# Rows for the experts that carry a weight and a place per expert, and a rewritten masked stage

## The chip, the cores and the metric

One core of one Trainium2 chip runs the whole kernel. The metric is device microseconds of one execution; less is better.

## The reference, cut to what matters

The input is 32 batches of 64 tokens with 256 values each, 2048 tokens in all, and a context of the same shape. Two layers follow each other; each is an attention to the context and a mixture of experts, and each adds its result to `x`.

```python
x = x + L0_attention(layernorm(x), ctx, Wq, Wk, Wv, Wo)       # 8 heads, over channels
x = x + L0_ffn(layernorm(x), gate_w, w1, b1, w2, b2, w3, b3, sw1, sb1, sw2, sb2, sw3, sb3)
x = x + L1_attention(layernorm(x), ctx, mask)                  # masked, one head
x = x + L1_ffn(layernorm(x), gate_w, wg, wu, wd, sg, su, sd)

# L0_ffn: 16 experts, 2 per token, 176 hidden values, shared expert of 352
probs = softmax(x @ gate_w.T); topw, topi = top_k(probs, 2)
cw[token, topi] = topw
y = sum over e of cw[:, e] * ((silu(x @ W1e.T + B1e) * (x @ W3e.T + B3e)) @ W2e.T + B2e)
# L1_ffn: 32 experts, 6 per token, 96 hidden values, shared expert of 192
topw, topi = top_k(sigmoid(x @ gate_w), 6); topw = topw / (sum(topw) + 1e-20)
# L1_attention: softmax over 64 context rows where the mask holds; 0 where it holds nowhere
```

## The kernel before, in words

The 2048 tokens are 16 tiles of 128 (`NT`), one token per partition; `m.x` keeps all of them in SBUF through the whole run. `program` (L134) runs six stages, each ended by `m.phase.end()`, a barrier of all engines: `setup`; `attend_heads`, the first attention with the routing and the shared expert of layer 0; `experts` of layer 0; `attend_masked`, the same for layer 1; `experts` of layer 1; `finish`.

Within a stage each engine runs its own program, and only semaphores tie them. `pipeline` (L82) writes the order: a step of an engine takes work of several tiles at different distances (tile t of the attention, t-1, t-3 and t-4 of the routing), the first and last steps are written out, and the rest is a hardware loop whose body holds two steps in the attention stages and eight in `experts` (`RING`).

**Routing.** For each tile PE computes the logits, DVE takes the eight largest (L481) and their indices (L489), makes a one-hot row per choice (L497), sums them to `chosen` (L505), and PE counts by two bf16 matmuls (L524, L525) how many tokens chose each expert before. From this come the slot of each choice in its expert's list and the weight. The row of a choice is 258 words: 256 inputs, the place of the result, the weight (`ROW`). ACT copies the normed input into one row per choice (L619: two in layer 0, six in layer 1, two buffers), DVE writes place and weight (L563, L612), and POOL sends each choice by an indirect DMA of 128 rows to the lists in DRAM (L630). At the end DVE and PE make tables (L656 to L695): for every row tile of the lists its expert and its first row. In the heads stage PE also turns the weights (L639) and adds the experts' output bias by a matmul of 17 rows (L789), twice per tile, into the sum of the shared expert (L791). POOL computes the inverse standard deviation of the norms (L363) and queries less attended (L998).

**Experts.** 48 row tiles in layer 0 (32 full, 16 ends) and 128 in layer 1 (96 and 32). Before a round of eight `table_values` (L105) loads the experts' numbers from the tables into registers of the engine that needs them: PE in both layers, DVE only in layer 0 for the input bias (L1295). SP loads the rows (L1176) into a ring of eight and, for the first 16 or 32 tiles, writes zero rows behind each list's end (L1186). Per tile PE transposes the rows (L1210), multiplies by gate and up weights (L1217), transposes the hidden values (L1224) and multiplies down (L1231). DVE copies the transposed hidden values (L1312), keeps the place (L1307), scales by the weight in layer 1 (L1318; ACT does it in layer 0) and multiplies gate by up (L1301). POOL sends the results to their places (L1350).

**Finish.** SP loads six results per token, 768 KB a tile, into two buffers; DVE adds them in four operations (L1710 to L1716); ACT stores.

Of the kernel before, what the change touches and what calls it, by code (L numbers as in the profile page):

```python
# [31 lines left out]
DEST = D  # L32
WEIGHT = D + 1
ROW = D + 2
# [3 lines left out]
TABLE_STEPS = 11  # L38


class Layer:


    def __init__(self, n, experts, top, f, fchunk, bias, shared, fs):
        self.n, self.experts, self.top, self.f, self.fchunk = n, experts, top, f, fchunk
        self.bias = bias
        self.shared, self.fs = shared, fs
        self.full = TOKENS * top // P
        self.tiles = self.full + experts
        self.zero_row = experts * LIST  # L50
        self.list_rows = self.zero_row + P
        self.out_rows = TOKENS * top
# [81 lines left out]
def program(nc, a, out):  # L134
    ctx = ExitStack()
    with ctx:
# [20 lines left out]
        m.b2 = sb("b2", [17, D])  # L157
        m.mask8 = sb("mask8", [P, NT, S], U8)
# [6 lines left out]
        m.iota_e = [sb("iota_e0", [P, 2, 16]), sb("iota_e1", [P, 6, 32])]  # L165
        m.bias_in = None
        m.list0 = [sb("list0_0", [P, 16]), sb("list0_1", [P, 32])]
        m.dest = [sb("dest0", [P, NT, 2], I32), sb("dest1", [P, NT, 6], I32)]
        m.zrow = [sb("zrow0", [P, ROW]), sb("zrow1", [P, ROW])]
# [5 lines left out]
        m.lists = [nc.dram_tensor(f"lists{l.n}", (l.list_rows, ROW), F32, kind="Internal").ap() for l in LAYERS]  # L175
# [14 lines left out]
        attend_masked(nc, m, a)  # L190
        m.phase.end()
        experts(nc, m, LAYERS[1])
        m.phase.end()
        finish(nc, m, out)


def small_loads(m, a):

    l = LAYERS[0]
    loads = [(m.gate[0][:, :, :], a["gate0"].rearrange("(c p) e -> p c e", p=P)), (m.b2[:, :], a["b2aug"]),  # L200
# [7 lines left out]
    for h in range(2):  # L208
        loads.append((m.mask8[64 * h:64 * h + 64, :, :], a["mask"].rearrange("(t h) s -> h t s", h=2)[h:h + 1, :, :].to_broadcast([64, NT, S])))
# [23 lines left out]
def setup(nc, m, a):  # L233

    ctx = ExitStack()
    with ctx:
# [5 lines left out]
        it = ctx.enter_context(nc.sbuf_tensor("iota_tmp", [P, 6 * 32 + 1], I32))  # L242
        with nc.Block() as block:
# [17 lines left out]
            def _(pool):  # L261
# [9 lines left out]
                for l in LAYERS:  # L271
                    g.iota(m.zrow[l.n][:, DEST:DEST + 1].bitcast(I32), pattern=[[1, 1]], base=l.out_rows,
                           channel_multiplier=1).then_inc(s_zrow, 1)
# [9 lines left out]
                then(g.iota(it[:, 192:193], pattern=[[1, 1]], base=0, channel_multiplier=1))  # L283
                then(g.tensor_copy(m.iota_p[:, :], it[:, 192:193]))
                for l in LAYERS:
                    k, e = l.top, l.experts

                    g.iota(m.dest[l.n][:, :, :], pattern=[[P * k, NT], [1, k]], base=0, channel_multiplier=k)

                    numbers = it[:, 0:k * e].rearrange("p (k e) -> p k e", k=k)  # L290
                    then(g.iota(numbers, pattern=[[0, k], [1, e]], base=0, channel_multiplier=0))
                    g.tensor_copy(m.iota_e[l.n][:, :, :], numbers)
                    then(g.tensor_scalar(m.list0[l.n][:, :], numbers[:, 0, :], float(LIST), 0.0, ALU.mult, ALU.add))

            @block.vector
            def _(dve):
                v = nc.vector
                v.memset(m.w_att[:, :, :], 0.0).then_inc(s_zero, 1)
                for l in LAYERS:
                    v.memset(m.zrow[l.n][:, 0:D], 0.0)  # L300
                    v.memset(m.zrow[l.n][:, WEIGHT:ROW], 0.0).then_inc(s_zrow, 1)
                v.memset(m.tab[:, :, :], 0)

# [5 lines left out]
class Norms:  # L309

    def __init__(self, nc, ctx, m, name, h_lag):
# [5 lines left out]
        self.out = [sb("queries", [D]), sb("input", [D])]  # L320
# [4 lines left out]
    def tile(self, u, j, side):  # L325

        return tile_of(u, j, 1 if side == Q else -self.h_lag)[0:2]

    def sides(self, u, j):
        return [side for side in (Q, H) if exists(self.tile(u, j, side)[0], NT)]  # L330


def norm_stats(nc, dve, m, n, u, j, side, x):

    hold(dve, m)
    nc.vector.bn_stats(n.stats[:, j % 2, side, :], x).then_inc(n.s_stats[side], 1)


def norm_mean(nc, dve, m, n, u, j):

    for side in n.sides(u, j):
        dve.wait_ge(n.s_stats[side], n.tile(u, j, side)[0] + 1)
        hold(dve, m)
        nc.vector.bn_aggr(n.mv[:, j % 2, side, :], n.stats[:, j % 2, side, :]).then_inc(n.s_mv[side], 1)


def norm_var(nc, dve, m, n, u, j):

    for side in n.sides(u, j):
        dve.wait_ge(n.s_mv[side], n.tile(u, j, side)[0] + 1)  # L350
    if n.sides(u, j):
        nc.vector.tensor_scalar(n.var[:, j % 2, :], n.mv[:, j % 2, :, 1], EPS, None, ALU.add).then_inc(n.s_var, 1)  # L352


def norm_rstd(nc, pool, m, n, u, j):

    i = u * 2 + j
    if not n.sides(u, j):
        return
    for side in n.sides(u, j):  # L360
        wait_reuse(pool, n.s_out[side], n.tile(u, j, side)[0], 2)
    pool.wait_ge(n.s_var, i + 2)
    nc.gpsimd.tensor_tensor(n.rstd[:, j % 2, :], n.var[:, j % 2, :], m.mhalf[:, :], ALU.pow).then_inc(n.s_rstd, 1)  # L363


def norm_shift(nc, dve, m, n, u, j):

    if n.sides(u, j):
        dve.wait_ge(n.s_rstd, u * 2 + j + 2)
        nc.vector.scalar_tensor_tensor(n.shift[:, j % 2, :], n.mv[:, j % 2, :, 0], -1.0, n.rstd[:, j % 2, :],  # L370
# [3 lines left out]
def norm_apply(nc, act, m, n, u, j, side, x, readers):  # L374

    t, b = n.tile(u, j, side)
    act.wait_ge(n.s_shift, u * 2 + j + 2)
# [1383 lines left out]
```

## Time and profile before

| | us |
|---|---|
| median of 3 runs | 820.34 (815.02 to 821.33) |
| the profiled execution | 819.96 |
| its span | 818.1 |
| PE busy (weight loads) | 618.4 (519.5) |
| DVE, ACT, POOL busy | 457.8, 342.4, 344.4 |
| DMA moved | 114.31 MB |

The span goes from the first to the last instruction that the profile records; the execution's own time holds 1.86 us more. Each engine's busy time is summed over stages with different limits, so the shares over the whole span say little; the stages are read one by one, by windows between their borders at 6.8, 224.2, 367.8, 546.9 and 761.4 us. In a timeline, the bracket behind an instruction is the time its engine stood idle before it and what ended that; an instruction without one followed at once.

### The profile page before, as it was taken

To read this page: it belongs to the slowest core of one execution; us is meant where nothing else is said; L and a number is where in the kernel's file an instruction comes from. 1 tells how busy PE (TensorE), PEld (TensorE's weight loads), DVE (VectorE), ACT (ScalarE), POOL (GpSimd) and SP (SyncE) were. 2 spreads that over 40 slices of the span, in tenths; PEclk is the share of its full clock that TensorE was granted. 3 is DMA by queue.
4 is the path that set the end of the run, shared out by engine and by line. 5 is a ranking of instruction groups with operands and counts; after the bars stand their busy time and mean duration, and the time that the engine had idled before them with its cause. 6 is when DMAs were issued, how large, how long until landed. Compare 5 with 4: busy or idle time off the path is not lost. (4 is left out here: it accounts for less than half of the span.)

```text
span 818.1 us, 18520 instructions
## 1 busy us (share of the span) xinstructions
PE 618.4 (76%) x3914; PEld 519.5 (63%) x3915; DVE 457.8 (56%) x1943; ACT 342.4 (42%) x1012; POOL 344.4 (42%) x385
## 2 busy tenths in 40 slices
PE   2799999997489999952777777729899999997000
PEld 1578888876367777732666666617788888986000
DVE  1576666664234444425767866425566666665465
ACT  2677777752034343423555555204333333332000
POOL 4133333331013333331477777713566666657000
PEclk9999999997589999985677978659999999999555
DMA  6533333500054222206567663227765554343696
GB/s 164 159 105 101 97 102 100 200 34 20 13 163 132 97 89 56 63 24 195 176 212 226 220 217 130 101 63 212 220 209 177 167 167 142 100 117 96 225 298 201
DMA packets 81675, 114.31 MB, mean 140 GB/s; under 512 B 16413, under 2 KB 67420, under 8 KB 81506
## 3 DMA queue, kind: packets, MB, share of 16 engines
q1 hardware_dynamic: 64450, 77.75, 33.2%
q0 software_dynamic: 14592, 33.73, 11.2%
q10 hardware_dynamic: 2592, 2.36, 0.8%
q8 instruction: 15, 0.25, 0.1%
q14 instruction: 26, 0.21, 0.1%
HBM read 71.39 MB, written 48.68 MB: 147 GB/s over the span
## 5 line engine op out<-in xcount | busy, mean ns | idle before, releaser
L1350 POOL DMA_INDIRECT results<-moe_y,moe_result_places x176 | 172.4, 979 | 204.6 <-DVE moe_result_places L1307 56.8
L630 POOL DMA_INDIRECT lists<-route_rows,route_slot x128 | 126.0, 984 | 116.1 <-DVE route_slot L557 56.9
L1217 PE MATMUL bank<-w_in,moe_rowsT 128*128 x704 | 171.7, 366 | 0.0
L1217 PEld LDWEIGHTS bank<-w_in,moe_rowsT 128*128 128x128 f32 x704 | 128.1, 192 | 19.7 <-issue 0.5
L1231 PE MATMUL banks<-w_out,moe_hiddenT 96*128 (+1 forms) x448 | 128.3, 385 | 6.5 <-DVE moe_hiddenT L1312 6.3
L737 PE MATMUL banks<-route_hT,sw_in 128*96 128x128 f32 (+1 forms) x640 | 93.5, 311 | 12.4 <-DVE x_all L800 12.4
L737 PEld LDWEIGHTS banks<-route_hT,sw_in 128*96 128x96 f32 (+1 forms) x640 | 86.7, 203 | 15.6 <-issue 15.6
L1210 PE MATMUL bank<-ident,moe_rows 128*128 128x128 f32 x352 | 70.2, 282 | 28.6 <-DMA moe_rows<-lists 22.2
L1257 ACT ACTIVATE moe_rowsT<-bank 128x256 f32<-128x256 f32 x176 | 66.7, 379 | 53.0 <-PE bank L1210 51.7
L1210 PEld LDWEIGHTS bank<-ident,moe_rows 128*128 128x128 f32 x352 | 48.5, 144 | 51.0 <-DMA moe_rows<-lists 25.6
L1231 PEld LDWEIGHTS banks<-w_out,moe_hiddenT 96*128 96x128 f32 (+1 forms) x448 | 71.2, 190 | 14.7 <-issue 11.7
L1267 ACT ACTIVATE moe_silu<-bank 128x96 f32<-128x96 f32 x128 | 32.0, 250 | 105.9 <-PE bank L1217 105.9
L1301 DVE TENSOR_TENSOR moe_hidden<-bank,moe_silu 128x96 f32<-128x96 f32 x128 | 33.0, 258 | 73.9 <-ACT moe_silu L1267 65.9
L1312 DVE COPY moe_hiddenT<-bank 96x128 f32<-96x128 f32 (+1 forms) x176 | 55.6, 316 | 21.6 <-PE bank L1224 20.2
L1318 DVE TENSOR_SCALAR moe_y<-banks,moe_rows 128x256 f32<-128x256 f32 x128 | 61.6, 481 | 5.9 <-PE banks L1231 5.4
L791 PE MATMUL banks<-sw_out,shared_hidden 128*128 128x128 f32 (+1 forms) x320 | 56.0, 322 | 3.2 <-DVE shared_hidden L776 3.2
L1224 PE MATMUL bank<-ident,moe_hidden 128*96 128x128 f32 (+1 forms) x224 | 53.5, 274 | 0.5 <-DVE moe_hidden L1301 0.4
L791 PEld LDWEIGHTS banks<-sw_out,shared_hidden 128*128 128x128 f32 (+1 forms) x320 | 46.3, 219 | 7.8 <-DVE shared_hidden L776 3.6
L363 POOL TENSOR_TENSOR norm_rstd<-norm_var_eps,mhalf 128x2 f32<-128x2 f32 x37 | 26.6, 718 | 54.0 <-DVE norm_var_eps L352 44.3
L1295 DVE TENSOR_TENSOR moe_gate_up<-bank,bias_in 128x352 f32<-128x352 f32 x48 | 25.1, 524 | 43.1 <-PE bank L1217 43.0
L1267 ACT ACTIVATE moe_silu<-moe_gate_up 128x176 f32<-128x176 f32 x48 | 16.8, 349 | 73.1 <-DVE moe_gate_up L1295 73.1
L619 ACT ACTIVATE route_rows<-norm_input 128x512 f32<-128x512 f32 (+1 forms) x32 | 33.7, 1053 | 31.7 <-DMA lists<-route_rows,route_slot 31.7
(176 smaller groups left out, 1002.5 us busy)
## 6 DMA issues: line engine op xcount, KB each, us to landing
moe_rows<-lists SPq DMA_DIRECT2D x176, 129.0 KB, 2.2
finish_results<-results SPq DMA_DIRECT2D x16, 768.0 KB
lists<-zrow SPq DMA_DIRECT2D x48, 129.0 KB, 3.3
w_in<-in_wgu SPq DMA_DIRECT2D x16, 384.0 KB
w_in<-in_w SPq DMA_DIRECT2D x16, 352.0 KB
masked_results<-results SPq DMA_DIRECT2D x16, 256.0 KB, 2.8
w_out<-in_wd SPq DMA_DIRECT2D x16, 192.0 KB
w_out<-in_w SPq DMA_DIRECT2D x16, 176.0 KB
```

Of the source, the lines that this page charges most:

```text
L630: pool.indirect_dma_start(m.lists[r.l.n][:, :], bass.IndirectOffsetOnAxis(ap=r.slot[:, b, k:k + 1], axis=0), r.pay[:, b, k, :], None).then ...
L737: last = nc.tensor.matmul(bank[0:fs, c * P:(c + 1) * P], m.sw_in[s.l.n][:, d, half * s.l.fs + f0:half * s.l.fs + f0 + fs], r.hT[:, b, d, : ...
L791: last = nc.tensor.matmul(s.out[:, half, :], s.hid[0:fs, b, c, :], m.sw_out[l.n][0:fs, c, cols], start=(c == 0 and not l.bias), stop=(c == ...
L1210: last = nc.tensor.transpose(xT_ps[k % 2][:, c * P:(c + 1) * P], rows[:, k, c * P:(c + 1) * P], m.ident[:, :])
L1217: last = mm(gu_ps[k % 2][:, 0:2 * f], xT[:, k % 2, c, :], m.w_in[:, c, bass.ds(e * (2 * f), 2 * f)], start=(c == 0), stop=(c == DC - 1))
L1224: last = nc.tensor.transpose(hT_ps[k % 2][0:fc, c * P:(c + 1) * P], hid[:, k % 2, c * fc:(c + 1) * fc], m.ident[:, :])
L1231: last = mm(y_ps[k % 2][:, 0:D], hT[:, k % 2, c, :], w_out[:, c, bass.ds(e * D, D)], start=(c == 0), stop=(c == kc - 1))
L1257: nc.scalar.activation(xT[:, k % 2, :, :], xT_ps[k % 2][:, 0:D].rearrange("p (c n) -> p c n", c=DC), ACT.Copy).then_inc(s_xT, 1)
L1267: nc.scalar.activation(sil[:, k % 2, :], src, ACT.Silu).then_inc(s_sil, 1)
L1312: v.tensor_copy(hT[:, k % 2, :, :], hT_ps[k % 2][0:fc, 0:kc * P].rearrange("p (c n) -> p c n", c=kc)).then_inc(s_hT, 1)
L1318: v.tensor_scalar(y[:, k, :], y_ps[k % 2][:, 0:D], rows[:, k, WEIGHT:ROW], None, ALU.mult).then_inc(s_y, 1)
L1350: pool.indirect_dma_start(m.res[l.n][:, :], bass.IndirectOffsetOnAxis(ap=dest[:, k, :].bitcast(U32), axis=0), y[:, k, :], None, bounds_che ...
```

## The change

A row for the experts now holds 256 inputs, a place for every expert and a weight for every expert: 289 words in layer 0 (one more for the bias) and 320 in layer 1. There is one row per token instead of one per choice, in four buffers; ACT's norm writes its result straight into it, so the row copies go. The chosen experts are found by comparing the logits with those that `match_replace` has struck out, the slots by the eight largest of a product of `chosen` and rank; the start of each list enters the rank by a third bf16 matmul. Index, one-hot, place of choice and their operations go. Places count from 1, so each result buffer has one row more.

In `experts` DVE picks place and weight of the tile's expert out of the row, at an offset in a register, in both layers; it reads ten table values per round. The row loads wait for the transposes of the tile eight before instead of its scaled result.

In `attend_heads` the turned weights become rows 96 to 112 of the third chunk of the shared hidden values, and the matmul for the bias goes; POOL makes the masked stage's `fill`. In `attend_masked` the scores of both batches of a tile are one 128x128 product, with the fill added; one context load serves keys and values; the shared expert's result stays in `m.z`, which POOL adds in `finish`; DVE's order is new. All loops of the attention stages and of `finish` are written out. `finish` has four load buffers.

```diff
-ROW = D + 2
+        self.places, self.weights = slice(D, D + experts), slice(D + experts, D + 2 * experts)
+        self.row = D + 2 * experts + bias
...
+    v.memset(r.lg[:, b, e + k:e + 8], LOW).then_inc(r.s_pads, 1)
+    v.match_replace(r.left[:, b, :], r.lg[:, b, e:e + 8], r.lg[:, b, :], LOW).then_inc(r.s_left, 1)
+    v.tensor_scalar(r.sel[:, b, :], r.left[:, b, 0:e], ABSENT, None, ALU.is_lt).then_inc(r.s_sel, 1)
...
+    mm(r.rank_ps, m.upper[:, :], chosen, start=True, stop=False)
+    mm(r.rank_ps, m.ones[:, :], m.base[r.l.n][:, :], start=False, stop=False)
+    mm(r.rank_ps, m.ones[:, :], r.cum[:, :], start=False, stop=True).then_inc(r.s_rank, 1)
...
+    v.scalar_tensor_tensor(r.key[:, b, :], r.left[:, b, 0:e], ABSENT, r.rank_ps, ALU.is_lt, ALU.mult).then_inc(r.s_key, 1)
+        v.max(r.slot[:, b, :], r.key[:, b, :]).then_inc(r.s_slot, 1)
...
+    nc.vector.tensor_tensor_scan(r.pay[:, t % ROWS, r.l.places].bitcast(I32), m.onesf[:, 0:r.l.experts], r.sel[:, t % 2, :],
+                                 m.before[r.l.n][:, t:t + 1], ALU.mult, ALU.add).then_inc(r.s_places, 1)
...
         pool.indirect_dma_start(m.lists[r.l.n][:, :], bass.IndirectOffsetOnAxis(ap=r.slot[:, t % 2, k:k + 1], axis=0),
-                                r.pay[:, b, k, :], None).then_inc(r.s_sent[b], 16)
+                                r.pay[:, t % ROWS, :], None).then_inc(r.s_sent[t % ROWS], 16)
...
# attend_heads, PE
-            nc.tensor.matmul(s.out[:, half, :], r.cwT[:, b, :], m.b2[:, cols], start=True, stop=False)
+                            rows = fs + 17 if c == 2 else fs
+                            last = mm(out[:, half, :], hidden[0:rows, t % 2, c, :], m.sw_out[0][0:rows, c, cols], start=(c == 0), stop=(c == 2))
...
# attend_heads, POOL
+                    if 6 <= i < 14:
+                        part = slice(2 * (i - 6), 2 * (i - 6) + 2)
+                        g.tensor_scalar(m.fill[:, part, :], m.mask8[:, part, :, :].rearrange("p t h s -> p t (h s)"), -1.0, 1e30, ALU.add, ALU.mult)
...
# experts
-                    wait_reuse(sp, s_y, t, RING)
+                    wait_reuse(sp, s_xT_ps, t, RING)
...
-                    v.tensor_copy(dest[:, k, :], rows[:, k, DEST:DEST + 1].bitcast(I32)).then_inc(s_dest, 1)
+                    both = rows[:, k, D:D + 2 * l.experts].bitcast(I32).rearrange("p (w e) -> p w e", w=2)
+                    v.tensor_copy(at[:, k, :].unsqueeze(2), both[:, :, bass.ds(e, 1)]).then_inc(s_dest, 1)
...
-                             lambda i, count: table_values(nc, m, mybir.EngineType.DVE, 0, i - 1, count, l.experts - 1))
-                else:
-                    pipeline(dve, step, n, RING, 0, 4)
+                pipeline(dve, step, n, RING, 0, 4,
+                         lambda i, count: table_values(nc, m, mybir.EngineType.DVE, 0, i - 3, count + 2, l.experts - 1))
...
# attend_masked, DVE: the order of a step
+                    if following:
+                        add_first(t0)
+                    if before:
+                        recip_sums(t1)
+                    if following:
+                        add_second(t0)
+                    if before:
+                        drop_masked(t1)
+                    if following:
+                        norm_stats(nc, n, i, Q, m.x[:, t0, :])
+                    if before:
+                        residual(t1)
+                        norm_stats(nc, n, i, H, m.x[:, t1, :])
+                    norm_mean(nc, dve, n, i)
+                    norm_var(nc, dve, n, i)
+                    if now:
+                        fill_scores(t)
+                        max_scores(t)
+                    if routed:
+                        router_dve_top(nc, dve, r, t2)
+                        router_dve_chosen(nc, dve, r, t2)
+                    norm_shift(nc, dve, n, i)
...
# finish
+    BUFS = 4
+            @block.gpsimd
+            def _(pool):
+                for t in range(NT):
+                    nc.gpsimd.tensor_tensor(m.x[:, t, :], m.x[:, t, :], m.z[:, t, :], ALU.add).then_inc(s_x, 1)
```

## Rows read from the trace of the kernel before

**Rows 1.** Windows by stage: stretch, length, busy time per engine (instructions), granted PE clock, DMA, GB/s.

```profile
6.80:224.20 217.40, 183.59 (x1429) 153.67 (x1429) 124.73 (x579) 130.02 (x401) 61.56 (x73) 0.94 0.34 101
224.20:367.80 143.60, 123.85 (x576) 92.31 (x576) 60.77 (x192) 53.50 (x145) 47.21 (x48) 0.95 0.29 89
367.80:546.90 179.10, 118.48 (x757) 101.07 (x757) 112.42 (x589) 80.35 (x209) 106.96 (x114) 0.73 0.54 171
546.90:761.40 214.50, 192.46 (x1152) 172.46 (x1152) 124.30 (x512) 78.49 (x257) 125.18 (x128) 0.96 0.53 158
761.40:818.10 56.70, 0.00 (x0) 0.00 (x0) 34.13 (x64) 0.00 (x0) 0.00 (x0) 0.50 0.79 259
```

**Rows 2.** Timeline of PE, one tile of the heads stage: start, us, operation.

```profile
92.96 0.48 PE L789 MATMUL banks<-b,route_weightsT 17*128 17x128 f32 x2
93.37 0.93 PE L791 MATMUL banks<-sw_out,shared_hidden 128*128 128x128 f32 x6
...
96.58 0.17 PE L525 MATMUL bank<-route_chosen_before,ones 128*128 128x16 bf16 x1
```

**Rows 3.** Waits, experts of layer 0: total us, times, longest.

```profile
DVE moe_hiddenT L1312 <- PE bank L1224: 11.0, 5, 2.4
...
PE banks L1231 <- DVE moe_hiddenT L1312: 6.3, 5, 1.5
```

**Rows 4.** Timelines of DVE, then PE, at a round's border, experts of layer 1.

```profile
621.33 0.26 DVE L1301 TENSOR_TENSOR moe_hidden<-bank,moe_silu 128x96 f32<-128x96 f32 x1 [0.45 <-ACT moe_silu L1267]
622.11 0.29 DVE L1312 COPY moe_hiddenT<-bank 96x128 f32<-96x128 f32 x1 [0.52 <-PE bank L1224]
...
623.57 0.60 PE L1231 MATMUL banks<-w_out,moe_hiddenT 96*128 x2
```

**Rows 5.** Windows: the first tiles of layer 1's experts, the masked stage's end.

```profile
560.00:599.00 39.00, 34.78 (x208) 30.49 (x207) 22.81 (x92) 13.80 (x47) 22.61 (x24) 1.00 0.81 232
536.00:538.00 2.00, 0.00 (x0) 0.00 (x0) 1.72 (x12) 0.00 (x0) 0.00 (x0) 0.50 0.00 0
```

**Rows 6.** Costliest groups on the page, POOL: busy us, mean ns, idle before.

```profile
L1350 POOL DMA_INDIRECT results<-moe_y,moe_result_places x176 | 172.4, 979 | 204.6 <-DVE moe_result_places L1307 56.8
L630 POOL DMA_INDIRECT lists<-route_rows,route_slot x128 | 126.0, 984 | 116.1 <-DVE route_slot L557 56.9
```

**Rows 7.** Waits of POOL in the masked stage.

```profile
POOL lists L630 <- issue: 22.2, 78, 0.3
POOL lists L630 <- DVE route_rows L612: 10.4, 13, 2.4
```

**Rows 8.** Timeline of POOL in the masked stage; brackets: idle before, and releaser.

```profile
385.86 0.69 POOL L363 TENSOR_TENSOR norm_rstd<-norm_var_eps,mhalf 128x2 f32<-128x2 f32 x1 [6.69 <-DVE norm_var_eps L352]
393.42 0.69 POOL L363 TENSOR_TENSOR norm_rstd<-norm_var_eps,mhalf 128x2 f32<-128x2 f32 x1 [6.88 <-DVE norm_var_eps L352]
396.49 1.04 POOL L630 DMA_INDIRECT lists<-route_rows,route_slot  x1 [2.38 <-DVE route_rows L612]
...
427.52 0.72 POOL L363 TENSOR_TENSOR norm_rstd<-norm_var_eps,mhalf 128x2 f32<-128x2 f32 x1
...
435.81 0.72 POOL L363 TENSOR_TENSOR norm_rstd<-norm_var_eps,mhalf 128x2 f32<-128x2 f32 x1
...
533.84 0.96 POOL L630 DMA_INDIRECT lists<-route_rows,route_slot  x1 [0.30 <-issue]
```

**Rows 9.** Timeline of DVE while the masked stage fills.

```profile
384.44 0.21 DVE L1580 TENSOR_REDUCE masked_neg_row_max<-masked_scores 128x1 f32<-128x64 f32 x1
...
392.05 0.19 DVE L473 COPY route_logits<-bank 128x32 f32<-128x32 f32 x1
```

**Rows 10.** Timeline of DVE at the masked stage's end.

```profile
539.63 0.17 DVE L695 SCALAR_TENSOR_TENSOR tab<-route_tiles,list 1x32 int32<-1x32 f32 x1
```

**Rows 11.** Groups by line, finish (L1710) and heads stage (L998).

```profile
L1710 DVE TENSOR_TENSOR finish_sums<-finish_results 128x768 f32<-128x768 f32 x16 | 15.3, 957 | 25.6 <-DMA finish_results<-results 25.6
...
L998 POOL TENSOR_TENSOR q_less_attended<-norm_queries,attended 128x256 f32<-128x256 f32 x16 | 11.6, 727 | 34.6 <-DVE attended L1047 34.6
```

More of the change, by code:

```diff
@@ L347, in norm_var, with tile, sides @@
[L347 to L358, printed above, removed]
+    def tile(self, i, side):
+        return i + 1 if side == Q else i - self.h_lag
+    def sides(self, i):
+        return [side for side in (Q, H) if exists(self.tile(i, side), NT)]
@@ L779, in shared_pe_out @@
-def shared_pe_out(nc, pe, m, s, r, t, b):
-    l = s.l
-    pe.wait_ge(s.s_hid, (t + 1) * s.groups)
-    wait_reuse(pe, s.s_x, t, 1)
-    if l.bias:
-        pe.wait_ge(r.s_cwT, t + 1)
-    for half in range(2):
-        cols = slice(half * P, half * P + P)
-        if l.bias:
-            nc.tensor.matmul(s.out[:, half, :], r.cwT[:, b, :], m.b2[:, cols], start=True, stop=False)
-        for c, (f0, fs) in enumerate(l.shared):
-            last = nc.tensor.matmul(s.out[:, half, :], s.hid[0:fs, b, c, :], m.sw_out[l.n][0:fs, c, cols],
-                                    start=(c == 0 and not l.bias), stop=(c == s.chunks - 1))
-    last.then_inc(s.s_z, 1)
@@ L1116, in _ @@
+                v.memset(n.mv[:, :, :, :], 1.0)
+                v.memset(r.pay[:, :, l.row - 1:l.row], 1.0)
+                for each in LAYERS:
+                    for half, share in ((0, 32.0), (1, 2.0)):
+                        rows = slice(64 * half, 64 * half + 64)
+                        v.tensor_scalar(m.base[each.n][rows, :], m.iota_e[each.n][rows, :], share, None, ALU.mult)
                 v.memset(r.cum[:, :], 0.0).then_inc(r.s_cum, 1)
-                pipeline(dve, step, NT, 2, 1, 4)
+                each_slot(step, 1, 4)
@@ L1362, in attend_masked @@
     l0, l = LAYERS
+    e, fs = l.experts, l.shared[0][1]
     ctx = ExitStack()
@@ new lines, in logits, with shared_out @@
+                def logits(t):
+                    pe.wait_ge(r.s_hT_sb, t + 1)
+                    wait_reuse(pe, r.s_key, t, 1)
+                    router_pe_logits(nc, m, r, t)
+                def shared_out(t):
+                    pe.wait_ge(s_hid, t + 1)
+                    wait_reuse(pe, s_z, t, 1)
+                    for c in range(2):
+                        last = mm(z_ps, hidden[:, t % 2, c, :], m.sw_out[1][:, c, :], start=(c == 0), stop=(c == 1))
+                    last.then_inc(s_z_ps, 1)
@@ new lines, in shared_in, with step @@
+                def shared_in(t):
+                    wait_reuse(pe, s_hid, t, 1)
+                    for c in range(2):
+                        for half, part in ((0, gates), (1, ups)):
+                            for d in range(DC):
+                                first = half * l.fs + c * fs
+                                last = mm(part[:, c, :], m.sw_in[1][:, d, first:first + fs], r.hT[:, t % 2, d, :], start=(d == 0), stop=(d == DC - 1))
+                    last.then_inc(s_gu, 1)
+                def step(i):
+                    now, before, routed, shared, added = (exists(k, NT) for k in (i, i - 1, i - 2, i - 3, i - 4))
+                    if before:
+                        turn_probs(i - 1)
+                    if now:
+                        turn(i)
+                    if routed:
+                        turn_input(i - 2)
+                    if before:
+                        attend(i - 1)
+                    if now:
+                        scores(i)
+                    if routed:
+                        logits(i - 2)
+                    if added:
+                        shared_out(i - 4)
+                    if shared:
+                        shared_in(i - 3)
+                    if routed:
+                        router_pe_rank(nc, pe, m, r, i - 2)
```

1243 lines of the change are left out of this document (551 added, 692 removed).

## The prediction, before the changed kernel was run

> **What bounds the kernel now.** I began with the windows by stage [rows 1]: busy time of each engine between the borders of the five stages. Who is nearly full tells the bound. In the heads stage it is PE (183.6 us of matmul and 153.7 us of weight load in 217.4 us, while DVE, ACT and POOL are busy for 130 us at most). In the experts of layer 1 it is PE again (192.5 of 214.5). In the experts of layer 0 PE has 123.9 of 143.6. In the masked stage no engine is full, POOL is nearest once the issue between its sends is counted. The finish has no PE at all: DVE is busy 34 of 56.7 us beside a DMA share of 0.79. So five stages with five answers, and each part of the change is priced in its own stage.
>
> **Heads.** The change folds the bias of the experts' outputs into the third shared chunk. It takes away the matmul pair L789 once per half. From the timeline [rows 2], L789 starts at 92.96 and the next matmul at 93.37, so a pair holds PE for 0.41 us; there are two pairs per tile and 16 tiles: 13.1 us. The chunk that takes the 17 rows in has more rows, not more columns, so I charge it nothing. Added: one more bf16 matmul per tile in the rank sum, like L525 with 0.17 us; overlapped it costs less, bounds 0 and 0.17, I take 0.07, that is 1.1 us. The net is **-12** (-8 to -14). ACT's row copies, DVE's one-hot work and POOL's eight new mask operations lie beside PE. What could eat the gain is that a stage with 12 us less on PE waits for another engine; ACT and DVE have over 80 us of idle there.
>
> **Experts of layer 0.** The weight of a row now sits at a place that depends on the expert, so DVE reads 10 table values into registers per round of eight tiles where it read 8. The waits [rows 3] show what 8 cost: the copy of the hidden transpose L1312 stands idle 11.0 us in 5 rounds (2.2 us each), and PE's L1231 waits 6.3 us for it in the same five. Two values more cost between nothing (a fixed cost) and 2.2 x 2/8 = 0.55 us, and PE is already waiting there, so all of it shows: 0 to 2.8, **+2**.
>
> **Experts of layer 1.** Here DVE read no values and now reads 10. At a round's border [rows 4] the multiplication L1301 ends at 621.33 + 0.26 = 621.59 and the transpose's copy L1312 starts at 622.11, only 0.52 us later; PE's next use, L1231, starts at 623.57. With 10 reads in between, the copy starts 2.2 us (fixed cost) to 2.75 us (by number) after 621.59 and lasts 0.29: it ends at 624.1 to 624.6, and PE is late by 0.5 to 1.05 us. The 128 tiles have 14 rounds in the loop and the entry of the tail, 15 borders: 7.5 to 16, I take the middle, **+12**. PE recovers nothing of it, since its matmuls fill this stage [rows 1]. No row of this stage shows the reads on DVE; the bounds from below are 0 (rival B) and come from the other layer's rows.
>
> A row grows from 1032 to 1280 bytes. In the first tiles of this stage DMA is busy 0.81 at 232 GB/s [rows 5]; over 39 us and 24 tiles that is 377 KB a tile, a row load, a tile of zero rows and a tile of results of about 130 KB each. The first two grow, two thirds of the bytes, so the share rises by 0.81 x 0.24 x 2/3 = 0.13 to 0.94, still under 1. The load also waits for less than before (for the transposes of the tile eight back, no longer for its scaled result), which can only help. PE waits little for it now; **+1** (0 to 4).
>
> **Masked stage.** Three gains, none of them on PE. First, POOL. Its sends L630 last 0.984 us [rows 6] with 22.2 us in 78 gaps of pure issue [rows 7], 0.285 each. 96 sends are 121.8 us; 13 rstd operations L363 of 0.72 us and a gap are 13. From the first send at 396.49 to the end of the last at 534.80 [rows 8] are 138.3 us, so 3.5 us above that floor, and the waits say 10.4 us in 13 for DVE's last weight operation L612 [rows 7], less the first (2.4) and the gaps that would be there anyway (12 x 0.285): 4.6. In the steady step, 427.52 to 435.81, POOL already runs at the floor: 6 x 1.27 + 0.72 = 8.3 us. The shorter DVE chain (no index, one-hot, place of choice) can take away 3.5 to 4.6 and no more: -4. Second, the fill. Until the first send, one step lasts 7.56 us (385.86 to 393.42) while POOL stands 6.9 us for the variance. In the new order mean and variance come ahead of the filling and maximum of the scores and the logits, and the scores' four small matmuls and two copies become one product and one copy; by the durations of what moves behind, four operations of 0.2 us, two of which are in [rows 9], about 1 us less in each of four steps, 0 to 6: -4. Third, the end. The last table operation starts at 539.63 [rows 10], five us behind the last send; from 536 to 538 no DMA moves [rows 5]. The new slots come earlier than the last sends, so counts and tables can be done while POOL still sends: 0 to 3.8, -3.8. Together **-12** (-6 to -15). POOL stays the bound of this stage, and its 96 sends are not fewer.
>
> **Finish.** The loads of 768 KB have four buffers in place of two; DVE waits 25.6 us for them [rows 11], some of it the first load. Of this I take **-3** (0 to -4.5), as the DMA share of 0.79 [rows 1] cannot pass 1. POOL's 16 additions of 256 columns (0.727 us each by L998 [rows 11], 11.6 us) run while the first loads arrive, so I cost them at nothing; without that cover each delays one sum of DVE.
>
> The setup and the barriers I leave as they are. The sum is -12 + 2 + 12 + 1 - 12 - 3 = -12. The profiled execution took 819.96 us, 1.86 beyond its span, and stands 0.4 below the median of the runs. 819.96 - 12 = **808 us**.
>
> **A rule against the change.** In [rows 11] DVE's additions of two SBUF tiles run without POOL beside them, so no row shows the two together. The Trainium skill, "SBUF — State Buffer", section "Who interferes with whom", says that a DVE operation with two SBUF inputs and a GpSimd operation that reads SBUF exclude each other, and the later one blocks. By that rule POOL's additions would lie beside DVE's not as cover but in line; it becomes the rival D.
>
> **Rivals.** A, the forecast: 808.
> B, the reads on DVE are hidden in layer 1. For: DVE is idle for 90 us of that stage, and if the reads took under 1.7 us at the border, L1231 would not see them. Against: 2.2 us in [rows 3]. The time would be 808 - 12 = 796.
> C, the other side: a send's cost grows with its bytes. The row copied by POOL's indirect DMA is 24% longer. If the 0.984 us were bytes, each of 96 sends would take 0.24 us more, in the one stage where POOL sets the pace: +23, that is 831. It turns the change into a loss from 12 / 96 = 0.125 us a send. For: nothing excludes it. Against: L1350 sends 1024 bytes in 979 ns and L630 1032 bytes in 984 ns [rows 6], and both have 128 rows, so the number of rows may set it; with sizes so near, these rows decide nothing.
> D, DVE and POOL in line at the finish: 34.1 + 11.6 = 45.7 us of work in line with a first load, against 0.79 x 56.7 = 45 us of DMA; the gain of 3 goes and up to 3 more, so 811 to 814.
> E, the masked stage does not shorten, because DVE's new order only moves the wait: the norm's variance now waits for the attended rows of the tile before. Then 808 + 12 = 820, no change.
>
> **How the numbers follow.** A 0.44, B 0.18, C 0.13, D 0.10, E 0.15. A's own spread by its bounds is 800 to 818. A difference under 1% (812.1 to 828.5) is not told from none. Faster by more: A to 65%, all of B, half of D and little of E: 0.54. Slower by more: most of C, a little of the others, since a rewrite this wide can bring a wait I do not price: 0.14. The rest, 0.32, within 1%. The range of 8 in 10 runs from below B's middle, 793, to 826, which leaves out most of C and the lowest of B.
>
> **What will show it.** Step by step in the changed profile: heads shorter by 12 us with no L789 left and PE still without holes; layer 1 with an idle of 2.2 to 2.75 us on DVE at each round's copy of the hidden transpose and 15 waits of PE behind it; layer 0 with 2.6 us in place of 2.2; sends of POOL still near 0.98 us (1.2 would be C); the tables ending within 1 us of the last send; the masked stage near 167 us; DVE's wait at the finish below 23 us, and its sums not longer than 0.96 us beside POOL. I am wrong if the reads cost much less or more than 2.5 us, if PE in the heads stage meets a new wait, or if the first POOL rstd operations still come 7.5 us apart.

## The result

The changed kernel takes 811.31 us (median of 20 runs, 802.63 to 815.89) where the kernel before took 820.27 (20 runs). The ratio is 0.9878, with an interval of 0.9848 to 0.9909; like every ratio below it leaves out runs more than 1.5% above the fastest of their kernel. The forecast was 808 us. The total came out near it by luck: all five terms were mis-sized, and the misses cancelled.

By stage, with the borders where SP issues the next stage's first load (in the profiled executions; the span went from 818.1 to 809.1 us):

| stage | before | after | moved | forecast |
|---|---|---|---|---|
| heads | 217.4 | 200.0 | -17.4 | -12 |
| experts, layer 0 | 143.6 | 150.7 | +7.1 | +2 |
| masked | 179.1 | 170.7 | -8.4 | -12 |
| experts, layer 1 | 214.5 | 235.9 | +21.4 | +13 |
| finish | 56.7 | 45.0 | -11.7 | -3 |

The windows by stage of the changed kernel, to be laid beside [rows 1]:

```profile
6.80:206.80 200.00, 167.58 (x1381) 143.70 (x1381) 117.88 (x518) 120.26 (x369) 65.17 (x81) 0.93 0.39 113
206.80:357.50 150.70, 128.87 (x576) 94.92 (x576) 61.53 (x192) 53.60 (x145) 47.21 (x48) 0.92 0.31 91
357.50:528.17 170.67, 115.05 (x645) 96.33 (x645) 103.13 (x490) 56.15 (x177) 107.04 (x114) 0.77 0.56 185
528.17:764.10 235.93, 196.34 (x1152) 173.69 (x1152) 124.80 (x512) 78.31 (x257) 125.37 (x128) 0.97 0.54 165
764.10:809.10 45.00, 0.00 (x0) 0.00 (x0) 37.62 (x64) 0.00 (x0) 14.16 (x16) 0.50 0.87 327
```

In layer 1 PE does the same 1152 instructions in 196.3 us of work, 3.9 more than before (in experiment 3, which has no holes at the borders, it is 192.2 again); the other 17.5 us of the longer stage are holes, that is time in which PE stands idle. In layer 0 PE has 5.0 us more work in the same 576 instructions, at a lower granted clock. In the finish the DMA share rose to 0.87, but what was moved per us rose more, from 259 to 327 GB/s.

**Layer 1.** Waits of PE in that stage (total in us, times, longest), then a border between two rounds of eight tiles, DVE first and PE below:

```profile
PE banks L1098 <- DVE moe_hiddenT L1181: 21.9, 16, 1.8
```

```profile
607.53 0.26 DVE L1169 TENSOR_TENSOR moe_hidden<-bank,moe_silu 128x96 f32<-128x96 f32 x1 [0.42 <-ACT moe_silu L1134]
610.86 0.29 DVE L1181 COPY moe_hiddenT<-bank 96x128 f32<-96x128 f32 x1 [3.07 <-issue]
...
611.28 0.69 PE L1098 MATMUL banks<-w_out,moe_hiddenT 96*128 x2 [1.48 <-DVE moe_hiddenT L1181]
```

This is the place of [rows 4]: the 0.52 us ahead of the copy are now 3.07, ended by no other engine, and PE waits 1.48 us behind it. Sixteen such waits are 21.9 us, about the whole growth of the stage.

**Layer 0.** The waits for the copy are 8.9 us in 6, where [rows 3] had 6.3 in 5. The rest is the clock. Two of the borders in the timeline of PE, then one window behind the first and one late in the stage at full speed (third number from the end: the granted clock):

```profile
264.32 1.50 PE L1098 MATMUL banks<-w_out,moe_hiddenT 88*128 x4 [1.75 <-DVE moe_hiddenT L1181]
...
334.90 1.12 PE L1098 MATMUL banks<-w_out,moe_hiddenT 88*128 x4 [1.40 <-DVE moe_hiddenT L1181]
```

```profile
265.00:268.00 3.00, 3.00 (x8) 1.72 (x7) 0.75 (x3) 1.09 (x3) 0.79 (x1) 0.50 0.36 96
...
317.00:322.00 5.00, 5.00 (x25) 3.81 (x24) 2.09 (x7) 2.21 (x7) 1.97 (x2) 1.00 0.22 63
```

Behind the waits of 1.73, 1.75 and 1.91 us PE ran at 1.2 GHz (0.50) for some 3.5 us each time; behind those of 0.54, 1.40 and 1.58, and behind all five of before (0.98 to 1.51), it stayed at 2.4. Three stretches at half speed lose about 5 us, the 5.0 us of extra PE work.

The length of the wait alone does not decide this. In experiment 3, whose layer 0 is the same code, the same border has the same wait, with the same matmuls ahead of it:

```profile
265.29 1.13 PE L1098 MATMUL banks<-w_out,moe_hiddenT 88*128 x4 [1.75 <-DVE moe_hiddenT L1181]
```

Behind it the granted clock stays at 1.00, and the next border's wait ends 22.10 us later, where it is 23.75 us in the changed kernel. So one fall costs 1.65 us. Experiments 2, 7 and 8 kept the full clock at this border too, behind 1.74 us, while experiment 9 lost it behind 1.72; and in layer 1 of the changed kernel a wait of 1.80 us brought no fall. What decides between the two stays open.

**Heads.** In the timeline of PE no L789 is left. The twelve matmuls of the shared output and the next one:

```profile
87.74 1.60 PE L676 MATMUL banks<-sw_out,shared_hidden 128*128 128x128 f32 x12
89.27 1.09 PE L685 MATMUL bank<-kB,qT 128*64 128x256 f32 x8
```

They take 1.53 us; with L789 they took 2.55 (from 92.96 to 95.51). The finish and the masked stage are shown with the experiments that bear on them.

### The profile page after: what moved, and what is told of

Read it like the earlier page. It is cut to its first block and busy times, and to the rows that moved or that the text cites. A ratio compares the mean times of both kernels' runs of the same rounds, so it can differ in the third digit from the quotient of the medians.

```text
span 809.1 us, 16988 instructions
## 1 busy us (share of the span) xinstructions
PE 607.8 (75%) x3754; PEld 508.6 (63%) x3755; DVE 447.0 (55%) x1785; ACT 308.3 (38%) x948; POOL 362.3 (45%) x411
## 5 line engine op out<-in xcount | busy, mean ns | idle before, releaser
L1218 POOL DMA_INDIRECT results<-moe_y,moe_place_and_weight x176 | 172.6, 981 | 231.3 <-DVE moe_place_and_weight L1176 92.3
L1084 PE MATMUL bank<-w_in,moe_rowsT 128*128 x704 | 175.8, 372 | 0.0
L512 POOL DMA_INDIRECT lists<-route_rows,route_slots x128 | 126.4, 987 | 92.3 <-DVE route_slots L494 59.5
L1098 PE MATMUL banks<-w_out,moe_hiddenT 96*128 (+1 forms) x448 | 130.6, 391 | 31.0 <-DVE moe_hiddenT L1181 30.8
L1188 DVE TENSOR_SCALAR moe_y<-banks,moe_place_and_weight 128x256 f32<-128x256 f32 x128 | 61.7, 482 | 1.0 <-PE banks L1098 0.2
L695 PE MATMUL banks<-route_hT,sw_in 128*128 128x128 f32 (+1 forms) x384 | 51.1, 295 | 1.6 <-DVE x_all L913 1.6
L695 PEld LDWEIGHTS banks<-route_hT,sw_in 128*128 128x128 f32 (+1 forms) x384 | 47.9, 198 | 1.8 <-issue 1.8
L1332 PEld LDWEIGHTS banks<-route_hT,sw_in 128*96 128x96 f32 x256 | 37.3, 197 | 2.0
L1332 PE MATMUL banks<-route_hT,sw_in 128*96 128x128 f32 x256 | 38.0, 313 | 0.0
L1404 ACT ACTIVATE masked_shared_tanh<-banks 96x256 f32<-96x256 f32 x16 | 6.1, 379 | 76.5 <-PE banks L1332 76.5
```

The costliest lines, as they stand in the source:

```text
L512: pool.indirect_dma_start(m.lists[r.l.n][:, :], bass.IndirectOffsetOnAxis(ap=r.slot[:, t % 2, k:k + 1], axis=0), r.pay[:, t % ROWS, :], No ...
L695: last = mm(bank[0:fs, c * P:(c + 1) * P], m.sw_in[0][:, d, half * l.fs + f0:half * l.fs + f0 + fs], r.hT[:, t % 2, d, :], start=(d == 0), ...
L1084: last = mm(gu_ps[k % 2][:, 0:2 * f], xT[:, k % 2, c, :], m.w_in[:, c, bass.ds(e * (2 * f), 2 * f)], start=(c == 0), stop=(c == DC - 1))
L1098: last = mm(y_ps[k % 2][:, 0:D], hT[:, k % 2, c, :], w_out[:, c, bass.ds(e * D, D)], start=(c == 0), stop=(c == kc - 1))
L1188: v.tensor_scalar(y[:, k, :], y_ps[k % 2][:, 0:D], at[:, k, 1:2].bitcast(F32), None, ALU.mult).then_inc(s_y, 1)
L1218: pool.indirect_dma_start(m.res[l.n][:, :], bass.IndirectOffsetOnAxis(ap=at[:, k, 0:1].bitcast(U32), axis=0), y[:, k, :], None, bounds_che ...
```

## The experiments

The theory after the result: DVE's table reads are what lengthened both expert stages; the fold of the bias into the third chunk gave the heads stage; the finish was held by its two buffers. The rivals: the longer rows or the pick of place and weight lengthened layer 1, the written-out loops gave heads and finish. A row of dots in an edit stands for lines left out.

**1. The reads alone, unused.** The kernel before, with reads on DVE in layer 1:

```diff
-                    pipeline(dve, step, n, RING, 0, 4)
+                    pipeline(dve, step, n, RING, 0, 4,
+                             lambda i, count: table_values(nc, m, mybir.EngineType.DVE, 0, i - 3, count + 2, l.experts - 1))
```

> The kernel before, with one thing added: in the experts of layer 1 DVE reads ten table values per round and does not use them. Theory (the reads stand in DVE's own order and make PE late at each border of a round): that stage grows from 214.5 us by 20 to 22 us, DVE stands idle about 3.1 us ahead of the copy of the hidden transpose at each border, PE waits about 1.4 us there, some 16 times; total near 841. Rival (the stage grew by the longer rows and the earlier loads): the stage stays within 3 us of 214.5 and the total near 820.

The time was 823.03 us, the ratio 1.0006 (0.9969 to 1.0044), the stage 215.9. The trace has 18534 instructions, 14 more than before, where some 170 reads were to come: nothing used the values, and the reads do not show in the program (the fifth kernel, which uses them, has 287 more, 128 of them its copies). The run says nothing on them, and a fifth one repeats it.

**2. Eight reads in place of ten** in layer 1:

```diff
-                         lambda i, count: table_values(nc, m, mybir.EngineType.DVE, 0, i - 3, count + 2, l.experts - 1))
+                         lambda i, count: table_values(nc, m, mybir.EngineType.DVE, 0, i - 3, count + (2 if l.bias else 0), l.experts - 1))
```

> The changed kernel, reading eight values per round in layer 1 in place of ten (the two left out are used in layer 0 alone). Theory, cost by number: two reads are 0.61 us at each of 16 borders, PE's wait falls from 1.37 to about 0.76 and the stage from 235.9 to about 226; total near 801. Rival, a cost per round whatever the number: 235.9 and 811 stay.

803.49 us, ratio 0.9791 (0.9743 to 0.9839); the stage 228.7, 7.2 us less. PE's waits for the copy:

```profile
PE banks L1098 <- DVE moe_hiddenT L1181: 14.3, 15, 1.4
```

21.9 us became 14.3. So the cost grows with the number of reads, by (21.9/16 - 14.3/15)/2 = 0.21 us each; the rival, a cost per round whatever the number, falls. The expectation of 0.31 counted the whole idle of 3.07 us as reads, but the kernel before has 0.6 us of idle there without any (9.2 us in 16).

**3. One read per tile in layer 1**, where DVE waits for ACT:

```diff
                     if exists(p3, n):
                         keep_hiddenT(p3, q3)
+                    if exists(p3, n) and l.bias:
                         keep_places(p3, q3, r3, e[0])
                     if exists(p4, n) and not l.bias:
                         scale(p4, q4, r4)
+                    if exists(p3, n) and not l.bias:
+                        keep_places(p3, q3, r3, table_values(nc, m, mybir.EngineType.DVE, 0, p3, 1, l.experts - 1)[0])
...
-                         lambda i, count: table_values(nc, m, mybir.EngineType.DVE, 0, i - 3, count + 2, l.experts - 1))
+                         (lambda i, count: table_values(nc, m, mybir.EngineType.DVE, 0, i - 3, count + 2, l.experts - 1)) if l.bias else None)
```

> The changed kernel, but in layer 1 DVE reads one value per tile, ahead of the multiplication of gate by up, where it waits 0.45 us per tile for ACT; place and weight are picked there too. Theory: read and pick (0.31 + 0.15) just fit into that wait, no PE wait is left at the borders, the stage falls from 235.9 to 214 to 217 and the total to about 790. Rival 1 (longer rows cost time of their own): the stage stays above 222. Rival 2 (a read alone costs more than one of ten): the multiplication comes late in every tile, 128 times 0.2 us or more, and the stage is above 240.

781.88 us, ratio 0.9535 (0.9504 to 0.9566); the stage 211.3. In the timeline of DVE the read is the idle ahead of the pick, and the multiplication follows at once:

```profile
604.37 0.17 DVE L1176 COPY moe_place_and_weight<-moe_rows 128x2 int32 x1 [0.33 <-issue]
604.55 0.26 DVE L1169 TENSOR_TENSOR moe_hidden<-bank,moe_silu 128x96 f32<-128x96 f32 x1
604.72 0.28 DVE L1181 COPY moe_hiddenT<-bank 96x128 f32<-96x128 f32 x1
```

The same rows, the same pick and the same number of tiles give 211.3 us, 3.2 less than before: rows of 1280 bytes cost this stage nothing that shows. Of the 24.6 us to 235.9, 7.2 are the two reads fewer per round, by the second experiment, and the other 17.4 the place where the eight stand. The 3.2 us lie at the stage's start. PE's waits for rows there:

```profile
PE bank L1077 <- DMA moe_rows<-lists: 11.8, 3, 10.0
```

Before they were 14.6 us in 6, the longest 10.0 as well.

**4. The same in layer 0 as well**, one read ahead of the pick and one ahead of the addition of the bias:

```diff
+                    one = lambda t: table_values(nc, m, mybir.EngineType.DVE, 0, t, 1, l.experts - 1)[0]
...
+                    if exists(p3, n):
+                        keep_places(p3, q3, r3, one(p3))
                     if exists(p1, n) and l.bias:
-                        add_bias(p1, q1, e[2])
+                        add_bias(p1, q1, one(p1))
...
```

> As the one before, and in layer 0 too DVE reads its values tile by tile, two per tile: one ahead of the pick of place and weight, one ahead of the addition of the bias. Theory (layer 0 lost its 7 us to the longer read at the borders, part of it by PE's wait and the rest by the granted clock, which fell to half after these waits): the stage falls from 150.7 to 137 to 141 with no dip of the clock between 215 and 340 us; total near 779. Rival: 0.6 us of reads delay the addition of the bias in each of 48 tiles, and the stage stays above 146.

770.85 us, ratio 0.9402 (0.9357 to 0.9448). Layer 0's window:

```profile
203.05:339.60 136.55, 123.25 (x576) 92.88 (x576) 64.34 (x192) 51.48 (x145) 47.22 (x48) 0.94 0.33 101
```

No wait of PE for the copy is left and no window between 213 and 321 us is under a clock of 1.00. Of the 14.1 us to 150.7, 8.9 are PE's waits, and PE's work is 5.6 shorter (128.87 to 123.25), most of it the clock. The kernel before, too, had something to gain here: its stage took 143.6 us, 6.3 of them such waits.

**5. The reads alone, used**: the kernel before, with the reads of the first experiment and a copy of one word per tile that uses a value.

```diff
+                    if exists(p3, n) and not l.bias:
+                        v.tensor_copy(picked[:, q3, :], m.iota_e[1][:, 0, bass.ds(e[0], 1)])
...
```

> The kernel before; in the experts of layer 1 DVE reads ten table values per round and uses one of them per tile in a copy of one word, ahead of the multiplication of gate by up (in the earlier run of this kind nothing used the values, and the reads were not in its program). Theory, the reads make PE late: the stage goes from 214.5 to 234 to 238 us with about 3.1 us of idle on DVE at each border; total near 842. Rival, the stage of the changed kernel is longer by its longer rows or by the pick: it stays below 219 and the total near 822.

841.83 us, ratio 1.0269 (1.0202 to 1.0336); the stage 236.4. PE's waits in it:

```profile
PE banks L1232 <- DVE moe_hiddenT L1313: 22.0, 16, 1.6
```

With short rows and one source row per choice, the reads and a copy of one word in place of the pick add 21.9 us, and the waits are those of the changed kernel.

**6. The bias as a matmul of its own again:**

```diff
+                        mm(out[:, half, :], cwT[:, t % 2, :], m.b2[:, cols], start=True, stop=False)
                         for c, (f0, fs) in enumerate(l.shared):
-                            rows = fs + 17 if c == 2 else fs
-                            last = mm(out[:, half, :], hidden[0:rows, t % 2, c, :], m.sw_out[0][0:rows, c, cols], start=(c == 0), stop=(c == 2))
+                            last = mm(out[:, half, :], hidden[0:fs, t % 2, c, :], m.sw_out[0][0:fs, c, cols], start=False, stop=(c == 2))
...
-                    copy(hidden[96:113, t % 2, 2, :], cwT_ps).then_inc(s_cwT, 1)
+                    copy(cwT[:, t % 2, :], cwT_ps).then_inc(s_cwT, 1)
```

> The changed kernel with the bias of the experts' outputs as a matmul of its own again, two pairs per tile, in the heads stage. Theory by the traces (a pair costs 0.41 us, and the six matmuls behind it 0.10 more than six of twelve): 1.02 us per tile, the stage goes from 200.0 to about 216 and the step from 9.46 to 10.5 us. Rival (only the pair's own 0.41 us counts, the rest came from the written-out loops and the other order): the step is 10.3 us and the stage at most 213.5.

830.91 us, ratio 1.0146 (1.0107 to 1.0185); the heads stage 217.8, the step 10.49 us in place of 9.46. The timeline of PE:

```profile
101.84 0.48 PE L676 MATMUL banks<-b,weightsT 17*128 17x128 f32 x2
102.25 0.94 PE L678 MATMUL banks<-sw_out,shared_hidden 128*128 128x128 f32 x6
...
104.39 1.09 PE L687 MATMUL bank<-kB,qT 128*64 128x256 f32 x8
```

2.55 us against 1.53. A half's two matmuls of 17 rows take 0.41 us, and the six behind them 0.86 where six of an unbroken twelve take 0.77. Over 16 tiles the longer step is 16.5 us. The stage as a whole is 17.8 us longer than in the changed kernel, back at the 217.4 of before. Kernels with the same heads stage differ by up to 3.4 us (experiment 9), so all else in that stage comes to nothing only within that spread.

**7. Two buffers in the finish:**

```diff
-    BUFS = 4
+    BUFS = 2
```

> The changed kernel with two load buffers in the finish in place of four. Theory (two buffers let the next load begin only when a sum is done; the DMA share of 0.79 was wait, not a limit): the finish goes from 45.0 to 55 to 59 us, DVE waits for DMA again ahead of nearly every first sum. Rival (the written-out loop or the moved sum of the shared expert gave the gain): it stays below 49.

821.53 us, ratio 1.0012 (0.9975 to 1.0049); the finish 58.3. DVE's waits for it:

```profile
DVE finish_sums L1590 <- DMA finish_results<-results: 23.7, 12, 11.5
```

In the changed kernel the one wait left is the first load, 11.5 us. The two more buffers gave 13.3 us.

**8. POOL's additions moved** to the start of layer 1's experts:

```diff
+                if not l.bias:
+                    for t in range(NT):
+                        nc.gpsimd.tensor_tensor(m.x[:, t, :], m.x[:, t, :], m.z[:, t, :], ALU.add).then_inc(s_x, 1)
+                    pool.wait_ge(s_x, NT)
                 pipeline(pool, send, n, RING, 0, 0)
...
```

> The changed kernel with POOL's 16 additions moved from the finish to the start of the experts of layer 1, where POOL waits over 12 us for the first result. Theory (in the finish each of DVE's operations that meets an addition takes 0.4 to 0.55 us more, 3.5 us in all, and DVE is the bound there): the finish goes from 45.0 to 41.5, DVE's first sums last 0.95 again, and the stage of layer 1 stays within 1 us. Rival (the finish is bound by its loads, the longer sums are hidden): it stays at 44 to 45.5.

807.65 us, ratio 0.9817 (0.9733 to 0.9901); the finish 41.1. In the changed kernel DVE's third and last tile but one in the finish read:

```profile
776.24 1.47 DVE L1590 TENSOR_TENSOR finish_sums<-finish_results 128x768 f32<-128x768 f32 x1
777.75 0.83 DVE L1593 TENSOR_TENSOR x_all<-x_all,finish_sums 128x256 f32<-128x256 f32 x1
778.50 0.41 DVE L1594 TENSOR_TENSOR finish_sums<-finish_sums 128x256 f32<-128x256 f32 x1
...
802.62 0.95 DVE L1590 TENSOR_TENSOR finish_sums<-finish_results 128x768 f32<-128x768 f32 x1
803.61 0.42 DVE L1593 TENSOR_TENSOR x_all<-x_all,finish_sums 128x256 f32<-128x256 f32 x1
```

POOL's additions run from 764.13 to 778.29; a sum of DVE that meets them lasts 0.4 to 0.5 us longer, and once they are over the same sums take 0.95 and 0.42. With four buffers DVE has no holes here, so what it loses shows: 3.9 us. That is the exclusion that the Trainium skill, "SBUF — State Buffer", section "Who interferes with whom", states for a DVE operation with two SBUF inputs beside a GpSimd operation that reads SBUF; the trace agrees, and POOL's additions too are longer there, 0.92 us on average against 0.72 in this run.

In layer 1 this kernel's stage was 239.5 us, 3.6 longer. PE's waits at its first two borders were 2.03 and 2.19 us (1.28 and 1.80 in the changed kernel), and the clock fell to 0.50 behind both. The sixth kernel, which changes nothing there, had 239.0 with other long waits at the start, and with the reads spread out the same move leaves the stage at 211.4 (experiment 10), so this is not a price of the move itself.

**9. Tables ahead of the last shared expert**, in both attention stages:

```diff
                         router_pe_rank(nc, pe, m, r, i - 3)
+                        if i - 3 == NT - 1:
+                            router_pe_tables(nc, pe, m, r)
                         shared_in(i - 3)
...
+                    if t3 == NT - 1:
+                        router_dve_tables(nc, dve, m, r)
...
```

> The changed kernel with the counts of the experts and DVE's work on the tables taken right behind the last tile's rank and slots, in both attention stages, ahead of the last tile's shared expert on PE and DVE; only the two small products and the four copies into the table come later. Theory (the tables were late because PE and DVE do the last tile's shared expert first, and not for the sends): the gap from the last send of the masked stage to the first row load falls from 12.0 to 8 to 9.5 us, the heads stage from 200.0 to 195 to 197; total near 804. Rival (the end of the shared expert holds the stage's barrier as late as the tables did): both stages shrink by less than 1 us.

806.77 us, ratio 0.9828 (0.9794 to 0.9862). The heads stage fell to 194.2 us (in the kernels that leave it alone it was 196.6 to 200.0). The masked stage did not: 172.7. The last table operation, the last send and the first row load, from the timelines of DVE, POOL and SP:

```profile
510.44 0.17 DVE L577 SCALAR_TENSOR_TENSOR tab<-route_tiles,list 1x32 int32<-1x32 f32 x1
...
511.24 0.96 POOL L512 DMA_INDIRECT lists<-route_rows,route_slots  x1 [0.30 <-issue]
...
524.22 0.36 SPq L1061 DMA_DIRECT2D moe_rows<-lists  x1
```

The tables now end 1.6 us ahead of the send's end, and the load still comes 12.0 us behind it. In the changed kernel the same rows are:

```profile
515.19 0.96 POOL L512 DMA_INDIRECT lists<-route_rows,route_slots  x1 [0.30 <-issue]
...
520.97 0.17 DVE L567 SCALAR_TENSOR_TENSOR tab<-route_tiles,list 1x32 int32<-1x32 f32 x1
...
528.17 0.36 SPq L1043 DMA_DIRECT2D moe_rows<-lists  x1
```

Also 12.0, and 12.1 before [rows 8]. In every kernel here without a change to the row loads this gap is 12.0 to 12.1 us, wherever the tables end. The masked stage's end hangs on the sends; the tables behind them were never late. The theory falls there. The stage even grew by 2.0 us, since its last send came later; no run shows why. In the heads stage the theory holds: the first load comes 2.8 us behind the last table operation in the changed kernel as here, and the gap from the last send to it fell from 15.8 to 12.8 us.

**10. Together**: reads per tile in both layers, additions early, tables early.

> The changed kernel with three of the changes together: table values read tile by tile in both layers, POOL's additions at the start of the experts of layer 1, tables ahead of the last shared expert. Theory, if they add up: 770.9 less 3.5 to 4 less what the tables give (5 to 8): 759 to 763. Rival, POOL's additions meet DVE's reads and picks at the start of layer 1 or the tables' gain is lost to the clock: not under 767.

764.81 us, ratio 0.9298 (0.9270 to 0.9327). That lies between the 759 to 763 expected and the rival's 767. The parts add up but for the tables. In the heads stage the gap behind the last send is 12.8 us again, but that send came late (the stage is 197.0), and the masked stage is 172.3 us where the fourth kernel has 169.5. So by the stages little of the tables' gain is left; whether the runs keep more is lost in their spread.

**11. Row loads ahead of the zero rows' table reads**, on reads per tile and early additions, without the moved tables:

```diff
-                round_with_tails(0)
+                starts = values(1, 0, l.zero_row)
+                for k in range(RING):
+                    load(k, k, 0, starts[k])
+                ends = values(2, -TAB_PAD, l.zero_row)
+                for k in range(RING):
+                    sp.dma_start(m.lists[l.n][bass.ds(ends[k], P), :], m.zrow[l.n][:, :]).then_inc(s_tail, 16)
...
```

> The changed kernel with table values read tile by tile and POOL's additions early, and in both layers' experts SP reads the eight starts and issues the first eight row loads before it reads the eight ends for the zero rows. Where the 12.0 us between the masked stage's last send and the first row load are is open: in five kernels they are the same, whether the tables end 5 us behind the send or 1.6 us before it. Theory (part of it are SP's 16 reads ahead of the first load, 0.3 us each): the gap falls to 9.4 to 10 us in the masked stage, the heads stage shrinks by as much, total 762 or less (the same kernel with the old order, from its parts: 767). Rival (the gap is the landing of the sends and the barrier alone): it stays at 12.0 and the total at 767.

765.32 us, ratio 0.9337 (0.9298 to 0.9375), where 762 or less was expected; within their spread the same as the tenth. The same kernel with the old order of loads was not run. The gap behind the last send is 11.5 us instead of 12.0: eight reads of SP are 0.55 us, not 2.4. Of the 12 us, the sends' landing is some (in the ninth kernel DMA moves until 514, 1.8 us behind the last send), and the rest stays open: in that kernel's trace no compute engine has an instruction in it.

## Why the prediction was right in total, and where its steps failed

- **Heads, -12 for -17.4.** The step was right and its term too small: 13.1 us for the pairs, where the longer step of experiment 6 is 16.5. The pairs of L789 were priced at the 0.41 us up to the next matmul; the matmuls behind them were slower too, 0.10 us per half (experiment 6). The third rank matmul costs about 0.03 us, and PE met no new wait.
- **Layer 0, +2 for +7.1.** The waits grew by 2.6 us, inside the bounds. What was missing is the clock: behind three of the longer waits PE fell to 1.2 GHz, 5 us. A longer wait was priced at its length, and it costs 1.65 us more when the clock falls behind it.
- **Layer 1, +13 for +21.4.** The largest term, with mechanism, place and waits as described; its size was wrong. The bounds took the 2.2 us that eight reads cost in layer 0 [rows 3] as what they cost here, so 2.2 to 2.75 us for ten. Ten cost 2.9 us on average (DVE's 47.1 us of idle ahead of the copy in 16 borders) and eight 2.5; and there were 16 borders, not 15. The +1 for longer rows did not come: experiment 3 has the stage 3.2 us shorter than before with them. Rival B (reads hidden) is not what this kernel does; experiment 3 makes it true by moving them.
- **Masked, -12 for -8.4.** Of its three gains two came with the size forecast, the second by luck. From the first send to the end of the last there are 134.2 us in place of 138.3, -4.1, and POOL's waits for DVE there, 10.4 us in 13 before, are nearly gone but for the first:

```profile
POOL lists L512 <- DVE route_slots L494: 4.9, 4, 3.1
```

From the stage's start to the first send there are 24.4 us in place of 28.7, -4.3. But this is not 1 us in each of four steps: the first rstd operations of POOL were 2.7, 7.4 and 5.8 us apart where they had been 5.7, 7.4 and 7.6, so the first step gave 3, the second nothing; which part of the new order did it was not tested. The third, -3.8 for late tables, was wrong. It rested on the order of the last rows [rows 10] and on silent DMA; no row said that the tables were what the stage waited for. They did not come earlier either, ending 5.0 us behind the last send as before, and experiment 9, which moves them ahead of its end, shows that they were not what was waited for.
- **Finish, -3 for -11.7.** The step read the DMA share of 0.79 as nearness to a limit. With four buffers 327 GB/s went through a share of 0.87, where 259 had gone through 0.79: the bytes moved per us grew by 26% and the share by 10%, so the share said little on how much more could be moved. The waits of DVE for loads (25.6 us before, [rows 11]) said more, and all but the first load's went away. POOL's additions, put at nothing, cost 3.9 us (experiment 8).
- **Rivals.** C fell: a send takes 987 ns on the changed page (L512, 126.4 us for 128) with rows of 1156 and 1280 bytes, as against 984 with 1032 [rows 6]. D's mechanism is there with nearly the size of its price, 3.9 us, but it did not decide, since the finish shrank by more. E did not come.

The sum of what was missed was small only because too little gain in heads and finish (-14.1) stood against too little loss in the experts (+13.5) and a gain that did not come (+3.6).

## What to carry to other kernels

A register read of an engine stands in that engine's order: put it where the engine waits anyway, one per tile, and not in a block at a round's head. Here this takes the changed kernel from 811 to 771 us, some four times what the change had gained. Price a stage of loads by the waits of the engine that consumes them, not by the share of its DMA engines; and before a late step is called the end, find the wait that ends last there.

## What the runs showed of the hardware

- A table read costs DVE about 0.21 us in a block (PE's waits with ten and with eight reads). Alone ahead of a copy that uses it, it leaves DVE idle for 0.29 us on average (29.7 us in 103 times, experiment 3).
- In layer 0, behind PE waits of 1.73 to 1.91 us between full stretches, the granted clock was 0.50 for about 3.5 us; behind waits of up to 1.58 it was not. Behind waits of 1.74 and 1.75 us in four other runs, and of 1.80 in layer 1, it stayed at 1.00, so the wait's length alone does not say.
- Matmuls with 17 rows between those of 128 cost more than their own 0.41 us per pair: the six behind them took 0.86 us, six of twelve unbroken ones 0.77.
- A sum of two SBUF tiles on DVE took 1.47 us in place of 0.95, and 0.83 in place of 0.42, beside POOL's additions of two SBUF tiles.
